# Gate sums of a gated product taken from GpSimd: three of four banks through VectorE, and a new order of steps

## The diff under test

On the gate side ScalarE reads bank c = 0 alone, and VectorE adds c = 1, 2 and 3 on top of it, each addition waiting for the one before; the gate has one part only, and GpSimd adds nothing for it. The up side stays as it was: ScalarE c = 0 and 2, VectorE c = 1 and 3, GpSimd adds the two parts. The list of steps has a new order.

```diff
 GLU_GROUP = (
-    "<M3 B0 B1 B2 B3 B4 B5 <H3 <D2 B6 <D3 B7 B8 B9 B10 B11 B12 B13 B14 B15 B16 B17 B18 S0 B19 B20 M0 B21 B22 B23 H0 "
-    "S1 <D4 B24 M1 <D5 B25 H1 B26 S2 <D6 B27 M2 B28 B29 B30 B31 H2 <D7 D0 S3 W0 D1 ")
+    "<M3 B0 B1 <D2 B2 B3 <D3 B4 B5 B6 B7 B8 B9 B10 B11 B12 B13 <H3 B14 B15 B16 B17 B18 B19 <D4 M0 S0 B20 B21 B22 H0 "
+    "B23 S1 M1 <D5 B24 B25 <D6 B26 H1 M2 S2 <D7 B27 B28 B29 B30 B31 H2 D0 S3 D1 W0 ")
...
+    def begins(n):
+        side, c = n // C % 2, n % C
+        return c == 0 or side == 1 and c == 2
+
+    BEGUN, REST = ([(p, n) for p, kind, n in STEPS if kind == "B" and begins(n) is by_scalar] for by_scalar in (True, False))
... GpSimd
-                    pool.wait_ge(part_out, (turn + 1) // 2)
-                    a, b = part[:, u % PARTS, side, 0, :], part[:, u % PARTS, side, 1, :]
-                    nc.gpsimd.tensor_tensor(a, a, b, ALU.add).then_inc(summed, 1)
+                    if side == 1:
+                        pool.wait_ge(part_out, REST.index((p, n)) + 1)
+                        a, b = part[:, u % PARTS, side, 0, :], part[:, u % PARTS, side, 1, :]
+                        nc.gpsimd.tensor_tensor(a, a, b, ALU.add).then_inc(summed, 1)
... TensorE, before it writes a bank again
-                        pe.wait_ge(part_out if c % 2 else part_begun, (turn - BANKS) // 2 + 1)
+                        last = (p, n - BANKS) if n >= BANKS else (p - 1, n - BANKS + UNITS * PER_UNIT)
+                        if begins(last[1]):
+                            pe.wait_ge(part_begun, BEGUN.index(last) + 1)
+                        else:
+                            pe.wait_ge(part_out, REST.index(last) + 1)
... ScalarE
-                if kind == "B" and n % 2 == 0:
+                if kind == "B" and begins(n):
...
-                    a.wait_ge(summed, 2 * u + 1)
+                    a.wait_ge(part_out, REST.index((p, n * PER_UNIT + C - 1)) + 1)
                     nc.scalar.activation(gate, gate, ACT.Silu).then_inc(silu_done, 1)
... VectorE
-                if kind == "B" and n % 2 == 1:
+                if kind == "B" and not begins(n):
                     v.wait_ge(multiplied, turn + 1)
-                    v.wait_ge(part_begun, turn // 2 + 1)
-                    to = part[:, u % PARTS, side, c // 2, :]
+                    if begins(n - 1):
+                        v.wait_ge(part_begun, BEGUN.index((p, n - 1)) + 1)
+                    else:
+                        v.wait_ge(part_out, REST.index((p, n - 1)) + 1)
+                    to = part[:, u % PARTS, side, side * (c // 2), :]
                     nc.vector.scalar_tensor_tensor(out=to, in0=bank(turn), scalar=gu_scale[:, i, side, c:c + 1], in1=to,
                                                    op0=ALU.mult, op1=ALU.add).then_inc(part_out, 1)
... M
-                    v.wait_ge(summed, 2 * u + 2)
+                    v.wait_ge(summed, u + 1)
```

## The program it belongs to

```python
def dequant(q, s, g=128):            # q: [out, in], s: [out, in // g]
    return (q.reshape(O, In // g, g) * s[:, :, None]).reshape(O, In)
Wg, Wu, Wd = dequant(gate_q, gate_s), dequant(up_q, up_s), dequant(down_q, down_s)
gate_score = silu(einsum('bsh,ih->bsi', x, Wg))                 # h 512, i 1792
intermediate = gate_score * einsum('bsh,ih->bsi', x, Wu)
x = x + einsum('bsi,hi->bsh', intermediate, Wd)                 # x here is the normed input
```

## Where the time went without the edit

| what | value |
|---|---|
| time, median of 3 (lowest to highest) | 2404.56 us (2404.3 to 2406.45) |
| the profiled execution: time, span | 2404.51 us, 2402.7 us |
| mean granted TensorE clock | 0.986 |
| busy share of the span: PE, DVE, ACT, POOL | 95%, 49%, 41%, 36% |
| steps B of the gated product, first to last start | 904.1 to 1087.9 us |
| L385, ScalarE's read of a bank, x112 | 779 ns |
| L338, GpSimd's addition of two parts, x56 | 1477 ns |
| L427, VectorE's addition to x, x54 | 682 ns |
| L421, VectorE's low half, x28 | 724 ns |

### One profiled run, no edit

How to read it: one execution, slowest core, us unless ns; L and a number is a source line. 1 busy time by engine, 2 the same in 40 slices (tenths; PEclk the granted TensorE clock), 3 DMA queues, 4 the chain that set the end, 5 groups by cost and what they waited for, 6 DMA issues and landing times. The chain is left out here.

```text
span 2402.7 us, 32330 instructions
## 1 busy us (share of the span) xinstructions
PE 2284.1 (95%) x10960; PEld 1837.5 (76%) x10960; DVE 1172.4 (49%) x2052; ACT 993.2 (41%) x2592; POOL 858.6 (36%) x696
## 2 busy tenths in 40 slices
PE   7999999999999988998999997989999999998999
PEld 5888888888888876777877764667788777886887
DVE  6323223222223238985244453666676666765322
ACT  5534333434434336664365554643443334433000
POOL 3323131313223217772133321334444444442441
PEclk9999999999999999999999998999999999998999
DMA  4121010202011003211010003011101111101111
GB/s 152 37 57 45 31 57 17 70 4 74 17 57 44 13 24 100 80 44 40 14 27 27 27 1 119 1 60 44 39 28 39 35 35 32 34 18 35 53 48 39
DMA packets 54189, 103.17 MB, mean 43 GB/s; under 512 B 7392, under 2 KB 8928, under 8 KB 53984
## 3 DMA queue, kind: packets, MB, share of 16 engines
q1 hardware_dynamic: 48640, 86.67, 12.1%
q0 software_dynamic: 3024, 11.01, 1.5%
q10 hardware_dynamic: 2448, 4.52, 0.5%
HBM read 100.09 MB, written 2.10 MB: 43 GB/s over the span
## 5 line engine op out<-in xcount | busy, mean ns | idle before, releaser
L64 PE MATMUL ps<-l_wo_hi,l_heads_hi 128*128 128x512 f32 x608 | 248.6, 409 | 11.7 <-DVE l_heads_lo L2194 6.9
L64 PE MATMUL ps<-all_xn_hi,l_wq_hi 128*128 128x512 f32 x608 | 249.3, 410 | 0.0
L68 PE MATMUL ps<-all_xn_lo,l_wq_hi 128*128 128x512 f32 x608 | 240.3, 395 | 0.0
L67 PE MATMUL ps<-all_xn_hi,l_wq_lo 128*128 128x512 f32 x608 | 239.8, 394 | 0.0
L68 PE MATMUL ps<-l_wo_lo,l_heads_hi 128*128 128x512 f32 x608 | 238.6, 393 | 0.0
L737 POOL TENSOR_TENSOR l_probs<-l_probs,l_recip 128x512 f32<-128x512 f32 x64 | 66.7, 1042 | 481.2 <-DVE l_recip L1019 481.0
L67 PE MATMUL ps<-l_wo_hi,l_heads_lo 128*128 128x512 f32 x608 | 238.3, 392 | 0.0
L1009 DVE TENSOR_TENSOR l_probs<-ps,l_bias 128x512 f32<-128x512 f32 x64 | 44.3, 692 | 216.9 <-PE ps L809 216.8
L64 PEld LDWEIGHTS ps<-l_wo_hi,l_heads_hi 128*128 128x128 f32 x608 | 114.8, 189 | 38.4 <-DVE l_heads_lo L2194 8.8
L1512 POOL TENSOR_TENSOR l_q<-l_straight,l_crossed 128x512 f32<-128x512 f32 x64 | 82.7, 1293 | 151.5 <-DVE l_crossed L1736 150.9
L68 PEld LDWEIGHTS ps<-all_xn_lo,l_wq_hi 128*128 128x128 f32 x608 | 114.0, 188 | 27.8
(11 more groups left out here) (306 smaller groups left out, 5665.3 us busy)
## 6 DMA issues: line engine op xcount, KB each, us to landing
l_stage<-in_l_wq SPq DMA_DIRECT2D x76, 256.0 KB, 2.6
l_stage<-in_l_wo SPq DMA_DIRECT2D x76, 256.0 KB, 2.6
l_stage<-in_l_wv SPq DMA_DIRECT2D x43, 256.0 KB, 2.6
l_stage<-in_l_wk SPq DMA_DIRECT2D x43, 256.0 KB, 2.7
moe_stage<-in_experts SPq DMA_DIRECT2D x32, 256.0 KB, 2.6
glu_w<-in_glu_w POOLq DMA_DIRECT2D x14, 512.0 KB, 3.8
glu_scales<-in_glu_scale SPq DMA_DIRECT2D x7, 512.0 KB, 3.6
glu_stage<-in_glu_w POOLq DMA_DIRECT2D x7, 512.0 KB, 3.9
```

The lines of the kernel that those rows point to most:

```text
L64: ins = nc.tensor.matmul(out, wh, xh, start=first, stop=False)
L67: nc.tensor.matmul(out, wl, xh, start=False, stop=False)
L68: return nc.tensor.matmul(out, wh, xl, start=False, stop=last)
```

## Timing with the edit

About level: a run takes 0.29% more time than it did.

The changed kernel takes 2412.95 us (median of 7, 2407.77 to 2414.77) beside 2404.56 us before: a ratio of 1.0029, with a 95% interval of 1.0018 to 1.004. It is slower by 7 to 8 us, inside the forecast range. The profiled execution took 2414.77 us, with a span of 2413.0 us.

The account below looks back on a forecast made before the run. VectorE was taken to bound the pairs: 28 more reads put it 1.6 us over in each, 11 us in seven pairs. Half was counted on to come back, so 2404.6 + 5.5 gave 2410 us, range 2399 to 2423.

Parts of the forecast that it names:

- That VectorE bounds the stage: Gate and up stage: VectorE, busy 24.15 to 24.59 of 26 us, sets what is lost; GpSimd and ScalarE bound nothing.
- The sum of the reads: Each pair: four more VectorE reads, 2.98 us, make 27.57 us where 26 exist; 1.6 too much, 11 in seven pairs.
- give half of the 11 us back: Pair's last gate-up product may start before GpSimd's down weights, avoiding its hold (3.3 us a pair at stake); 5.5 us stay lost.
- The strongest way to a faster kernel: Product ahead of GpSimd in every pair: VectorE falls to 24.3 us, TensorE alone bounds the pairs, kernel takes 2400 us.

## Afterwards

### Why the prediction was right

The change moves 28 bank reads from ScalarE to VectorE, which frees GpSimd of the gate sums, and reorders the steps. The prediction was 2410 us, slower, and 2412.95 us was measured. The direction and the engine that bounds the pair were right. That the number came so near is in part luck: the loss in the pairs was forecast too small, and what was to give half of it back did not happen.

**That VectorE bounds the stage, and that GpSimd's and ScalarE's relief is worth nothing in the pairs: right.** In three 26 us stretches (934 to 1012 us) ScalarE's busy time was 11.9 to 12.8 us, where it had been about 16.5, and GpSimd's 11.1 to 13.4, where it had been 20.1, yet a pair grew from 26.85 to 29.64 us. Of TensorE's 10.5 us of idle time ahead of the gate and up matmuls, 10.1 ended with a bank read of VectorE.

**The main cause: four more reads a pair on a VectorE whose last product of gate and up GpSimd holds for 5.5 to 5.8 us in five of the pairs.** With the changed kernel left as it is and GpSimd merely kept from its down weights until that product was done, it took 0.69 us, where it had taken 5.49 to 5.76, a pair fell from 29.64 to 26.31 us and the kernel from 1.0029 to 0.9956 of the time before, from 2413.0 to 2393.0 us (before: 2404.56 and 2402.45 beside them). The 140 reads took 102.4 us there and 101.7 us in the changed kernel, so the reads without the hold fit into the pair (VectorE busy 24.1 of 26.3 us), and reads and hold together don't. The split of the reads without the new order took 2411.1 us, the new order without the split 2407.8 us, both beside 2402.45 us before.

**The sum of the reads, 1.6 us too much a pair and 11 us in all: too small.** It took a pair for 26 us (26.85 measured), let the new reads fill all of VectorE's idle time, and took no growth of the hold. With the new reads, the old order and the old hold of 4.0 us, VectorE was busy 27.2 us of a pair, 2.4 more than before, and still idle for 1.85, so a pair measured 29.06 us, 2.2 us over before; with the longer hold of the new order 29.64, 2.8 us over. Over the five intervals between the down weights' starts that is 14.2 us.

**That the pair's last product of gate and up would slip in ahead of GpSimd in part of the pairs and give half of the 11 us back: this step failed.** By its recorded start it was ahead, by 0.15 to 0.44 us in the five pairs, and it was held in each. It finished only after GpSimd's second operation, at the place where it had always finished, so that coming earlier lengthened the hold from 4.0 to 5.7 us. The trace of the kernel before had one such case already: in its first pair this product started at 931.34 us, 0.42 us ahead of GpSimd's operation at 931.76, and took 5.74 us. The total came out near the forecast because 4.6 us were given back elsewhere: the first pair ended that much earlier. In the kernel before, the first product of that first pair waited 2.77 us for GpSimd's sums, which had piled up behind the first down weights and ran 6.19 us in a row, and was then held 4.12 us; in the changed kernel it took 1.69 us. How much of the 4.6 us this pile explains, and how much the higher granted clock (1.00 instead of 0.89 from 904 to 934 us), was not separated. Some 0.5 us of it lay ahead of the pair already, where GpSimd's first operation starts at 906.61 instead of 907.14 us. With the new split alone the first pair ended 4.1 us earlier, with the new order alone 2.0 us.

```profile
915.02 6.19 POOL L338 TENSOR_TENSOR glu_part<-glu_part 128x512 f32<-128x512 f32 x5
```

```profile
917.65 4.12 DVE L415 TENSOR_TENSOR glu_part<-glu_part 128x512 f32<-128x512 f32 x1 [2.77 <-POOL glu_part L338]
```

**The strongest way to a faster kernel (the product ahead of GpSimd in every pair, VectorE at 24.3 us, 2400 us): the relief was right, its size was not.** The product did not slip in by itself. Made to go first by one wait, it left VectorE busy for 23.8 to 24.0 of 26 us, and the kernel took 2393.0 us, 9.4 below the 2402.45 beside it, where the prediction had put some 4 us on the pairs and a little on the start. Of the 8.7 us between the profiled spans, 4.1 were won by the end of the first pair, 2.4 in the five intervals and 2.2 after them.

**What the old split would do without any hold stays open.** Two tries at it, the down weights after the last low half or after the last product, took 2428.8 and 2407.2 us, because GpSimd's sums then stood behind the down weights and made new holds of 4.17 and 3.20 us. So what the 28 reads cost where nothing is held was not measured.

### What to carry to other kernels

When VectorE is nearly full, look at the few instances of an operation that take several times their usual length and at what GpSimd runs beside them: here some 5 us a pair lay in a single product, and one wait that ordered GpSimd behind it was worth 17 to 18 us, more than the change under study cost. Work moved off a helper engine paid here only when something was then done with its room; with the gate sums still on GpSimd, moving its long operations gained nothing in the two tries. Starting a held operation earlier won nothing here, as the end of the hold was set by the other engine.

### What the runs showed of the hardware

A product on VectorE with both inputs in SBUF was held through two GpSimd operations of 2.42 us each, though the record has it starting 0.15 us ahead of the first; it took 5.49 us instead of 0.69. GpSimd's third operation took 2.64 us where it took 2.41 to 2.42 with no such product waiting (pairs with the late down weights). VectorE's reads of a bank, with one input in PSUM, took 0.74 to 0.75 us beside the same operations, and a DMA issue of GpSimd beside the product cost it nothing (0.69 us).

The Trainium skill, SBUF — State Buffer, under "SBUF: two separate sides", calls the ports that VectorE and GpSimd share an exclusive lock, on which the loser blocks fully. The lengths here agree: GpSimd's two operations span 4.78 us (986.69 to 991.47), and with the product's own 0.69 that makes 5.47 of the 5.49 us, so no progress beside them is visible.
